# Making the next group's second base one-hot between the two maxima of the last late round

## What was changed

VectorE makes the next group's one-hot of rank 2 right behind the first maximum of the last late round, ahead of the second one. Before, it was made behind both maxima and the two steps of the fold. No instruction is added or taken away, and no other engine's program changes. The last group of all has no next group, and is as before.

```diff
@@ -953,8 +953,10 @@
                         make_late_hot(i, numbers[:, bass.ds(r + 2, 1)])
                 dve.reg_add(rounds_done, rounds_done, n)
                 done = dve.snap(rounds_done)
-                for i in range(2):
-                    take_late(s, i, done, 0)
+                take_late(s, 0, done, 0)
+                if more:
+                    make_hot(2, 1 - s)
+                take_late(s, 1, done, 0)
                 dve.reg_add(rounds_done, rounds_done, 1)
                 done = dve.snap(rounds_done)
                 for i in range(2):
@@ -963,7 +965,6 @@
                 dve.wait_ge(fold_step, g + 1)
                 nc.vector.tensor_tensor(agg_t[:, :], best[:, s, 0, 0, :], best[:, s, 0, 1, :], ALU.max).then_inc(agg_made, 1)
                 if more:
-                    make_hot(2, 1 - s)
                     take_pair(g + 1, 2, 1 - s)
                     make_hot(3, 1 - s)
                 if more:
```

## The computation

```python
def reference(x, adj, L0_gnn_W, L0_gnn_b):        # x (8, 1024, 128), adj (8, 1024, 1024)
    h = jnp.maximum(_layernorm(x, axis=-1), 0.0)
    mask = A != 0                                  # A = adj, X = h, S = 25
    scores = jnp.where(mask, pri, neg_inf)         # pri = -arange(N)
    vals, idx = jax.lax.top_k(scores, S)
    valid = vals > neg_inf
    feats = jax.vmap(lambda x, i: x[i])(X, idx)
    feats = jnp.where(valid[..., None], feats, neg_inf)
    agg = feats.max(axis=2)
    degree = mask.sum(axis=-1)
    agg = jnp.where((degree <= S)[..., None], jnp.maximum(agg, 0.0), agg)
    h = jnp.concatenate([X, agg], axis=-1)
    out = jax.nn.relu(jnp.einsum('bnf,fo->bno', h, W) + b)
    return x + out
```

## The kernel as it stood

| | before |
|---|---|
| median of 3 runs | 659.41 us |
| the profiled execution | 659.89 us (span 658.2 us) |
| TensorE matmuls (PE) busy | 589.7 us, 90% of the span |
| VectorE (DVE) busy | 595.3 us, 90% |
| ScalarE (ACT) busy | 400.2 us, 61% |
| GpSimd (POOL) busy | 96.1 us, 15% |
| VectorE maxima of the uses, L829, x224 | 269.9 us busy, 24.6 us idle before them |
| VectorE maxima of the late rounds, L835, x86 | 105.0 us busy, 15.4 us idle before them |
| VectorE base one-hots, L816, x64 | 77.8 us busy, 1217 ns each |

### Its profile

The page is one execution under the profiler, slowest core; times in us unless marked ns, Lnnn a source line. Parts: engine busy times, 40 slices in busy tenths (PEclk is TensorE's granted clock), DMA queues, the critical chain, the costliest instruction groups (busy, mean ns, idle before and its releaser), DMA issues.

```text
span 658.2 us, 9830 instructions
## 1 busy us (share of the span) xinstructions
PE 589.7 (90%) x2800; PEld 255.4 (39%) x2800; DVE 595.3 (90%) x731; ACT 400.2 (61%) x552; POOL 96.1 (15%) x142
## 2 busy tenths in 40 slices
PE   4578989899999999899998999899998999999886
PEld 2223434343434434344443434344443434443322
DVE  4965979999898999999999999999999998989996
ACT  3346827767486746958477666958477664836210
POOL 1400006000060002400060002400060000600000
PEclk9968989999999999999999999999999999999999
DMA  8745875858359583567558484557558362240100
GB/s 336 230 128 206 323 191 209 224 173 245 84 197 227 193 241 132 186 157 259 158 211 239 161 259 158 191 151 278 136 215 235 100 197 52 85 157 19 61 16 17
DMA packets 99438, 115.81 MB, mean 176 GB/s; under 512 B 66003, under 2 KB 85718, under 8 KB 94934
## 3 DMA queue, kind: packets, MB, share of 16 engines
q1 hardware_dynamic: 98262, 114.46, 55.3%
q10 hardware_dynamic: 1152, 1.05, 0.5%
HBM read 58.85 MB, written 20.97 MB: 121 GB/s over the span
## 4 chain that ended last, share of the span: by engine, by line
PE 32%; issue 29%; DVE 23%; POOL 6%; ACT 4%; DMA 3%; SPq 2%; DVEq 1%; POOLq 0%; ACTq 0%
PE picked L640 10%; PE picked L641 9%; DVE best L829 9%; PE ring L569 5%; DVE late_hot L841 4%; DVE best L835 3%; POOL h L400 2%; PE final L667 2%; PE final L671 2%; DVE hot L816 2%; DMA late_skew<-late 1%; POOL h L394 1%; POOL h L397 1%; ACT late L480 1%; PE side L598 1%
## 5 line engine op out<-in xcount | busy, mean ns | idle before, releaser
L829 DVE TENSOR_TENSOR best<-picked,best 128x1024 f32<-128x1024 f32 x224 | 269.9, 1217 | 24.6 <-PE picked L641 23.8
L640 PE MATMUL picked<-hot,h_hi 128*128 128x512 f16 x512 | 196.2, 383 | 11.5 <-DVE best L835 6.8
L641 PE MATMUL picked<-hot,h_lo 128*128 128x512 f16 x512 | 195.7, 382 | 0.0
L640 PE MATMUL picked<-late_hot,hi_skew 128*128 128x512 f16 x344 | 130.5, 379 | 25.3 <-DVE best L829 12.7
L641 PE MATMUL picked<-late_hot,lo_skew 128*128 128x512 f16 x344 | 130.4, 379 | 0.0
L835 DVE TENSOR_TENSOR best<-picked,best 128x1024 f32<-128x1024 f32 x86 | 105.0, 1221 | 15.4 <-PE picked L641 14.9
L467 ACT ACTIVATE late_rank<-ring,late_bias 128x512 bf16<-128x512 f32 x128 | 81.6, 686 | 58.9 <-PE ring L569 58.9
L475 ACT ACTIVATE chosen<-side,bias_cut 128x512 bf16<-128x512 f32 x120 | 82.5, 688 | 47.3 <-PE side L598 47.3
L467 ACT ACTIVATE rank<-ring,late_bias 128x512 bf16<-128x512 f32 x120 | 81.8, 682 | 16.1 <-PE ring L569 16.1
L498 ACT COPY best<-picked 128x1024 f32<-128x1024 f32 x32 | 32.4, 1014 | 87.3 <-PE picked L641 87.3
L640 PEld LDWEIGHTS picked<-hot,h_hi 128*128 128x128 f16 x512 | 50.2, 98 | 85.8 <-DVE best L829 15.5
(11 more groups left out here) (89 smaller groups left out, 488.4 us busy)
## 6 DMA issues: line engine op xcount, KB each, us to landing
adj_in<-in_adj_dram SPq DMA_DIRECT2D x15, 2048.0 KB, 8.4
picks<-kept SPq DMA_DIRECT2D x15, 1024.0 KB, 5.0
kept<-chosen SPq DMA_DIRECT2D x112, 128.0 KB, 3.0
late_skew<-late SPq DMA_DIRECT2D x32, 192.0 KB, 3.6
x_in<-in_x_dram SPq DMA_DIRECT2D x8, 512.0 KB, 6.3
late_skew<-late SPq DMA_DIRECT2D x16, 256.0 KB, 4.8
late_skew<-late SPq DMA_DIRECT2D x32, 128.0 KB, 3.6
xres<-in_x_dram SPq DMA_DIRECT2D x16, 256.0 KB, 2.7
```

The lines of the kernel that those rows point to most:

```text
L640: nc.tensor.matmul(dst, hi[:, slot, k, :], onehot, start=start, stop=False)
L641: return nc.tensor.matmul(dst, lo[:, slot, k, :], onehot, start=False, stop=stop)
L829: nc.vector.tensor_tensor(best[:, half, s, :, :], picked[s][:, :, :], best[:, half, s, :, :], ALU.max).then_inc(picked_read, 1)
```

## Forecast, written ahead of the run

TensorE was taken to bound the change of groups, VectorE the kernel behind use 5. A delay of 15 x 0.42 = 6.3 us gave 665.7 us; 665.6 us was expected, between 661.0 and 668.0.

## On the chip

The edit cost 1.0% of the run time.

The changed kernel takes 666.13 us (median of six runs, 663.44 to 667.14) against 659.19 us (median of six, 658.21 to 660.83): a ratio of 1.0102 with a 95% interval of 1.0083 to 1.0121. It is 6.9 us slower, where 665.6 us had been forecast.

A forecast was written before the change was run, and what follows sets the result against it.

The forecast's parts named there:

- TensorE bounds the group change and hands every delay on: At group changes TensorE already waits for the second PSUM tile, 0.45 us each, so a later release moves everything behind it.
- the delay is 0.42 us a change and 6.3 us in all: Between the two last maxima, a 1.13 us one-hot fills 0.63 us idle; second maximum 0.42 us later, 15 times, 6.3 us.
- the VectorE time taken away behind the folds is worth nothing: Behind the folds VectorE would be free near 323.98, but use 2's matmuls end at 324.19, now 324.61, so no gain.
- small gaps of TensorE might take up part of the delay: From use 1 to use 4, TensorE's small gaps partly absorb the 0.42 us delay, lowering the loss; thought likelier than a gain.
- The way to a faster kernel: At group changes, gaps absorb the delay and uses come as early as VectorE could: 0.7 us saved each, some 649 us; faster 0.05.

## Review

### Why the prediction was right

The main cause of the measured outcome is the later release of one PSUM tile. At each of the 15 changes from one group to the next TensorE waits for VectorE's last maximum of the late rounds before it can fill the second tile again. The change put a one-hot of 1.13 us from start to start into an idle stretch of 0.63 us ahead of that maximum. From start to start there was room for 0.71 us, since the two maxima start 1.85 us apart and the first takes 1.14. So the maximum moved by 0.42 us, and TensorE's wait for it grew from 6.8 to 13.1 us in all, from 0.45 to 0.87 us each time. With only half of the one-hot there (0.68 us busy) the maximum was not late, the wait was 6.8 us again, and the kernel took 659.06 us against 659.38 before.

Point by point:

- **That TensorE bounds the group change and hands every delay on.** Right. Behind the release the distances stayed the same: from the first fold to VectorE's maximum of the next group's fifth use (use 4) it is 7.57 us before and 7.57 after. Later in the group VectorE is the busy engine and had no slack to win the time back: groups are 0.40 us longer from fold to fold, over 12 groups.
- **That the delay is 0.42 us a change and 6.3 us in all.** Right as a size. The two maxima start 2.27 instead of 1.85 us apart, which is 0.42. Fifteen changes at 0.40 to 0.42 us are 6.0 to 6.3 us, where the medians differ by 6.9 us, with an interval from 5.5 to 8.0 us (0.83% and 1.21% of 659.19). The rest lies within that interval; the wait for a transfer at the first group change, 2.02 us in the profiled execution of before and none in that of after, shows one source of such scatter.
- **That the VectorE time taken away behind the folds is worth nothing.** Right. In the changed kernel VectorE was free 0.59 us before the third use's (use 2's) matmuls were done. With the one-hot made in both places, 15 more passes and 17 us more VectorE work, the kernel took 664.63 us against 666.13 for the change.
- **That small gaps of TensorE might take up part of the delay.** This was thought likelier than a gain, as a way to a smaller loss, and did not happen at the group change: from the last matmul of the third use to that of the fifth it stays 5.03 us. Over a whole group 0.40 of the 0.42 us are left.
- **The way to a faster kernel,** put at some 649 us, in which the uses come as early as VectorE could take them, had no room: it needed TensorE ahead of VectorE, and TensorE was the late one. The later fold was not what cost either: with the one-hot behind the second maximum and ahead of the folds, and ScalarE let go by the one-hot, the fold came 0.94 us later and the kernel took 658.87 us. In the changed kernel ScalarE's next stage, which waits for the fold, started 0.7 us after the fold had ended, right behind ScalarE's own copy, so it was not held either.

The strongest support is the doubled dose. With two one-hots between the maxima the second maximum came 1.55 us late, no instruction was added, and the kernel took 691.32 us. Fifteen times 1.55 us give 23.3 of the 31.9 us. The rest is about what the clock cost that fell behind seven of the changes, some 1.3 us each, as the last section shows.

A repeated gap of the same length on the engine that bounds a stretch is what the Trainium skill, in Perfetto Trace Analysis, section Optimization Strategy, reads as a possible sign that memory for the next tile is short. The trace agrees: the gap stands 15 times, 0.45 us long, ahead of the first matmul into the second PSUM tile.

### What to carry to other kernels

An idle stretch of one engine is free to use only up to its length, and only if what follows it is not what another engine waits for: put work there whose start-to-start time fits (with room for 0.71 us from start to start, half a one-hot of 0.67 us cost nothing here, and a whole one of 1.13 us cost 0.42 us each time). Before moving work out of a stretch, look whether the engine would wait there anyway; if so, its removal buys nothing, as the added pass of 1.13 us that cost nothing shows. Where two engines share two buffers, the instruction that frees a buffer goes first, and work that nobody needs yet goes behind it.

### What was not expected of the hardware

A wait of TensorE can cost more than its length. In the kernel with two one-hots between the maxima TensorE sat idle 2.0 us at each of 15 changes. After one of these waits, of 2.03 us, which ended at 371.35 us, the granted clock was 0.50 from 372 to 374 us and 0.66 over the 2 us behind them (1.2 GHz is 0.50, 2.4 GHz is 1.00), with matmuls of 128x512 at 0.42 us from start to start instead of 0.22. The profiled execution shows such a fall to 0.50 behind seven of the 15 waits, one of 2.00 us and six of 2.03. The other eight, of 1.97 to 2.04 us, are followed by 1.00, so the length of the wait alone does not tell. The groups of 34.94 us, with no fall at their start, grew by 1.57 us, about the delay itself, and those of 38.99 us, with one, by 2.87 us, 1.3 us more. As an estimate, 15 x 1.55 + 7 x 1.3 = 32.4 us, where 31.9 were measured. The profiled execution of the kernel before has one such fall as well: behind the wait of 2.02 us for a transfer the granted clock is 0.50 from 93 to 95 us. In the changed kernel, with waits of 0.87 us, the granted clock is 1.00 from 100 to 200 us and from 200 to 620 us.

The Trainium skill, in TensorE: Matmul & The Clock Gate, Part 1, states that an idle TensorE falls to half of its clock. The trace agrees behind seven of the 15 waits, with 0.50 granted, and behind the other eight it shows no fall; what decides between waits of nearly the same length was not settled here.

Half of a pass is more than half of its time: the one-hot of 128x2048 takes 0.68 us and that of 128x4096 1.22 us (0.67 and 1.13 us from start to start).
